# The choice of the expert interleaved with the normalisation, and the first mask read from TensorE's bank, in a transformer kernel on eight cores

## The chip, the cores and the metric

The kernel runs on the 8 cores of one Trainium2 chip. All cores run the same program. A pair of cores shares one batch of 512 tokens, and each core of a pair finishes half of them. The metric is the device time in microseconds (us) of the slowest core, as the median over executions.

## The reference, cut to what matters

The input has 4 batches of 512 tokens with 128 features. It goes through a block, through an attention by similarity of the normalised rows, and through the same block again. The part that the change touches is the second half of the block, the mixture of 4 experts:

```
def rmsnorm(x, w, eps=1e-06):
    return w * (x * rsqrt(mean(x * x) + eps))

def moe(x, gate_w, gate_b, W1, b1, W2, b2):
    logits = x @ gate_w.T + gate_b
    top = argmax(logits)
    onehot = one_hot(top, 4)
    h = relu(einsum('btd,ehd->bteh', x, W1) + b1)      # 4 experts, 512 hidden
    y = einsum('bteh,edh->bted', h, W2) + b2
    return einsum('btd,bte->btd', y, onehot)

x = x + mla_attention(rmsnorm(x, norm1_w), ...)
x = x + moe(rmsnorm(x, norm2_w), ...)
```

## The kernel before

The block is run in three passes of 256 tokens. Passes 0 and 1 are the two halves of the first block, of which each core of a pair computes all 512 tokens. Pass 2 (LAST in the code) is the second block for the core's own 256 tokens. Every engine walks over the same list of events, SCHEDULE, which is written out by hand as a string of letters (MERGE); each engine emits its part of an event, if it has one, in that order. So the order on an engine is fixed, and an instruction that waits holds up all behind it on its engine.

The chain of events at the change (CHAIN) is T_O, WO, T_X2, LOGIT, FROW, CHOSEN, split_x and four masks, one for each expert:

- LOGIT: TensorE multiplies by the gate's weights. VectorE (`choose`) scales, adds the bias, takes the maximum over 4 experts, compares (L1533), multiplies the result with a rank (L1539), takes the maximum again (L1531, the number of the chosen expert), compares again for the one-hot (L1533, 24 columns) and casts the number (L1536). The cast raises onehot_ready.
- FROW: TensorE spreads the factor of the normalisation over the partitions (L1028). VectorE (`norm2`, L1546) multiplies it in: n2T.
- CHOSEN: TensorE spreads the chosen number over the partitions (L997), ScalarE copies it from the bank to `chosen` (L742).
- split_x: VectorE splits n2T into a high and a low part (L1552, L1553).
- mask e: VectorE makes xe and xe_low, the two parts where the chosen number is that of expert e and zero elsewhere (L1565). mask_ready is raised by the second.
- T_OH: TensorE turns the one-hot (L1021), ScalarE copies it to ohT (L742). `own`: TensorE starts the sum of the output with the biases and what the idle experts would give (L1242), from ohT.
- HIDDEN0 to HIDDEN15: TensorE multiplies a quarter of an expert with the masked input, in three products (L934 high with xe, L935 high with xe_low, L936 low with xe); ScalarE applies relu (L892); `second` adds the result's product to the output (L1248).

In pass 2 the order of events is LOGIT, FROW, CHOSEN, split_x, mask 0, T_OH, mask 1, own, HIDDEN0, with nothing of another stage among them. In pass 0 and 1 they stand among other work: in pass 0 T_OH comes ahead of CHOSEN, and TensorE has two sums of the attention of pass 1 ahead of FROW and one behind it. In pass 1 they lie among the HIDDEN steps of pass 0 (HIDDEN11 to HIDDEN15), and T_OH comes just ahead of mask 0.

The banks of PSUM that these events use (`work0`, `work1` and, at times, half of a third pair, printed as `score`) are given out in turn by `work_banks`. WARM is a table of extra products (L1188) that TensorE makes ahead of some events, a fixed number of each: 6 ahead of CHOSEN in pass 2, 4 ahead of T_OUT1 of pass 1 (which stands behind `own` of pass 0), 6 ahead of HIDDEN14 of pass 0.

In the helper `then` VectorE raises a semaphore with an instruction and waits for it before the next one, which is how a result is read back by the same engine.

## Time and profile before

| what | us |
|---|---|
| median of 3 runs | 216.76 |
| the three runs | 216.87, 216.76, 215.28 |
| the profiled execution | 215.21 |
| its span (core 7, the slowest) | 213.5 |
| spans of the other cores | 209.4 to 213.2 |
| busy on core 7: TensorE | 181.2 (85%) |
| busy on core 7: VectorE | 118.5 (55%) |
| busy on core 7: ScalarE | 92.1 (43%) |

The span runs from the first to the last instruction of a core; the time of an execution also holds what lies around it. Busy shares are averages over the whole span, so they tell little of one stage. In the rows below PE is TensorE, DVE VectorE, ACT ScalarE. A row of the timeline gives the start in us from the span's start, the length in us, the engine, the line of the kernel, the operation, what it writes and reads, and in brackets how long the engine had been idle before it and what ended that. Products on TensorE are pipelined, so the length of one holds a part of the next. A row by stage gives the stretch, its length, the busy time of PE, PEld (weight loads), DVE, ACT and POOL with their counts, then the granted clock of TensorE as a share of full speed.

### The profile page before, as it was taken

What the parts mean: (1) busy time and instruction counts of PE and PEld (TensorE: products, weight loads), DVE (VectorE), ACT (ScalarE), POOL (GpSimd) and SP (SyncE); (2) the same over time, 40 slices, a digit from 0 to 9 for tenths busy, and PEclk for the clock granted to TensorE, in tenths of its full rate; (3) what the DMA queues carried; (4) which work ended last, traced back from release to release, by engine and by line L of the source; (5) the groups of instructions that cost most, each with busy time, mean ns of one, the idle gap of its engine ahead of it and who ended that gap; (6) DMA issues with size and microseconds to landing.
All of it is one profiled execution on the core that took longest, in us unless ns stands there. A gap on an engine that the chain in (4) does not pass through costs nothing. (4 is left out here: it accounts for less than half of the span.)

```text
span 213.5 us, 3879 instructions; the slowest of 8 cores (209.4 to 213.5 us)
## 1 busy us (share of the span) xinstructions
PE 181.2 (85%) x1387; PEld 118.5 (56%) x1387; DVE 118.5 (55%) x467; ACT 92.1 (43%) x173; POOL 52.0 (24%) x126
## 2 busy tenths in 40 slices
PE   2999798478986999899999999877898997677994
PEld 1543465223443445569979966644543645344994
DVE  4449498997877343442544136275779783136110
ACT  3052729300226569556536625221443637412452
POOL 7780001700323215400201021014000546620000
PEclk9999999758999699999999999999999999999799
DMA  2599000000000000000000000000000000000000
GB/s 61 119 185 297 18 0 0 2 0 5 0 0 0 3 0 5 0 3 0 0 3 2 0 3 0 0 0 3 0 0 2 2 3 0 3 0 0 3 0 25
DMA packets 3770, 3.97 MB, mean 19 GB/s; under 512 B 1572, under 2 KB 3240, under 8 KB 3496
## 3 DMA queue, kind: packets, MB, share of 16 engines
q1 hardware_dynamic: 3752, 3.74, 7.2%
q8 instruction: 11, 0.18, 0.3%
q14 instruction: 7, 0.06, 0.1%
HBM read 3.60 MB, written 0.13 MB: 17 GB/s over the span
## 5 line engine op out<-in xcount | busy, mean ns | idle before, releaser
L799 ACT ACTIVATE pT<-score 128x768 f32<-128x768 f32 (+2 forms) x40 | 30.4, 814 | 30.9 <-PE score L1230 30.9
L1248 PE MATMUL score<-w,hid 128*128 128x128 f32 x192 | 31.1, 286 | 0.5 <-ACT hid L892 0.2
L1463 DVE CUSTOM_DVE_ANT_0 score<-score,mask_q 128x128 f32<-128x128 f32 (+3 forms) x64 | 29.2, 522 | 3.7 <-PE score L1211 3.6
L1188 PE MATMUL work<-mask_q,ident_b 128*128 128x512 bf16 x99 | 28.6, 426 | 0.4 <-DVE own_rest L1348 0.4
L1248 PEld LDWEIGHTS score<-w,hid 128*128 128x128 f32 x192 | 26.1, 196 | 1.3 <-ACT hid L892 1.3
L892 ACT ACTIVATE hid<-work,b 128x256 f32<-128x256 f32 x38 | 17.9, 474 | 18.8 <-PE work L936 18.8
L668 POOL TENSOR_SCALAR_AFFINE_SELECT pT<-pT 128x256 f32<-128x256 f32 x32 | 13.0, 437 | 34.6 <-ACT pT L799 34.6
L1211 PE MATMUL score<-ks,qs 32*128 32x256 f32 (+3 forms) x96 | 16.6, 433 | 3.5 <-DVE row_max L1463 2.0
L1056 PE MATMUL work<-pT,v 128*32 128x256 f32 (+3 forms) x320 | 17.3, 343 | 2.3 <-POOL pT L668 1.2
L1463 DVE CUSTOM_DVE_ANT_0 score<-score,own_mask 128x512 f32<-128x512 f32 (+1 forms) x32 | 17.0, 588 | 3.9 <-PE score L1211 3.9
L688 POOL TENSOR_TENSOR pT<-pT,own_keep 128x128 int32<-128x128 int32 (+1 forms) x24 | 12.4, 547 | 25.7 <-ACT pT L799 25.7
L1188 PE MATMUL score<-mask_q,ident_b 128*128 128x512 bf16 x54 | 14.6, 385 | 4.3 <-DVE row_max L1463 4.2
L1188 PEld LDWEIGHTS work<-mask_q,ident_b 128*128 128x128 bf16 x99 | 10.1, 109 | 12.0 <-issue 5.0
L934 PE MATMUL work<-xe,w 128*128 128x256 f32 x38 | 14.5, 381 | 0.7 <-DVE xe_low L1565 0.7
L1211 PEld LDWEIGHTS score<-ks,qs 32*128 32x128 f32 x96 | 7.6, 192 | 13.2 <-issue 7.5
L1230 PE MATMUL score<-qs,ks 32*128 32x256 f32 (+3 forms) x160 | 11.7, 314 | 2.4 <-ACT pT L799 1.3
L1463 DVE DVE_READ_ACCUMULATOR2_ANT row_max<- 128x1 f32 x96 | 13.5, 140 | 0.0
L1565 DVE SCALAR_TENSOR_TENSOR xe<-chosen,n2T_high 128x256 fp32r<-128x256 bf16 x12 | 5.1, 425 | 14.9 <-PE work L936 11.4
L1056 PEld LDWEIGHTS work<-pT,v 128*32 128x32 f32 x320 | 8.5, 112 | 8.2 <-issue 1.6
L1230 PEld LDWEIGHTS score<-qs,ks 32*128 32x128 f32 x160 | 7.8, 189 | 7.8 <-issue 6.1
L935 PE MATMUL work<-xe_low,w 128*128 128x256 f32 x38 | 11.0, 289 | 0.0
L936 PE MATMUL work<-xe,w 128*128 128x256 f32 x38 | 10.9, 287 | 0.0
(247 smaller groups left out, 299.1 us busy)
## 6 DMA issues: line engine op xcount, KB each, us to landing
hid<-in_W1T SPq DMA_DIRECT2D x1, 1024.0 KB
w<-in_W2T SPq DMA_DIRECT2D x1, 1024.0 KB, 10.6
x_rows<-in_x SPq DMA_DIRECT2D x1, 256.0 KB, 2.9
cos<-in_cos SPq DMA_DIRECT2D x1, 256.0 KB, 3.9
turned_sin<-in_sin SPq DMA_DIRECT2D x2, 128.0 KB, 3.9
own_cos<-in_own_cos SPq DMA_DIRECT2D x1, 128.0 KB, 9.8
own_turned_sin<-in_own_sin SPq DMA_DIRECT2D x2, 64.0 KB, 9.4
pick_own<-in_pick_own SPq DMA_DIRECT2D x1, 128.0 KB, 8.5
```

Of the source, the lines that this page charges most:

```text
L668: ins = pool.affine_select(out=tile, in_=tile, compare_op=ALU.is_ge, fill=0.0, base=0, pattern=[[0, tile.shape[1]], [1, P]], channel_multi ...
L688: ins = pool.tensor_tensor(bits, bits, own_keep[:, 0:n, :].rearrange("p n q -> p (n q)").unsqueeze(1).to_broadcast([P, 2, n * STEP]), ALU. ...
L799: nc.scalar.activation(dst, src, ACT.Exp, scale=SCALE).then_inc(sc_free[i].sem, 1)
L892: nc.scalar.activation(hid[:, c % 4, 0:OWN], W[i][:, 0:OWN], ACT.Relu, bias=b1[:, c:c + 1])\
L934: pe.matmul(bank[:, 0:cols], high, x_high, start=True, stop=False)
L935: pe.matmul(bank[:, 0:cols], high, x_low, start=False, stop=False)
L1056: last = pe.matmul(bank[32 * j:32 * j + 32, q0:q0 + seen], v[:, col:col + 32], pT[:, g % 2, j, at:at + seen], start=(kt == 0 and g % 2 == ...
L1188: pe.matmul(bank[:, :], ident_b[:, :], mask_q[:, :], start=True, stop=True)
L1211: last = pe.matmul(SC[i][:, j, to:to + cols], q_rows[:, (first + qt) * P:(first + qt + 1) * P], k_rows[:, 0:cols], start=True, stop=True)
L1230: last = pe.matmul(SC[i][:, j, at:at + seen], k_rows[:, k0:k0 + P], q_rows[:, base + q0:base + OWN], start=True, stop=True)
L1248: last = pe.matmul(accum_y[:, t * P:(t + 1) * P], hid[:, c % 4, t * P:(t + 1) * P], w2[:, c, :], start=False, stop=(c == NCH - 1 and t == ...
L1463: ins = V_.tensor_tensor_reduce(SC[i][:, j, to:to + cols], SC[i][:, j, to:to + cols], masks[:, T - cols:T], 1.0, LOWEST, ALU.add, ALU.max, ...
```

## The change

In the new kernel VectorE's second maximum of the choice, the comparison for the one-hot and the cast move from `choose` into `norm2`, and the three wide operations n2T, n2T_high and n2T_low stand between them, one after each small one. `begun` raises the semaphore after an instruction and gives back the wait, which is then placed after the next instruction. `split_input` is gone (its event stays in the list and does nothing).

The first mask reads the chosen number from the bank that TensorE wrote, not from ScalarE's copy. ScalarE's copy moves to the event mask 0 and waits for mask_ready; mask 1 waits for the copy. `work_banks` keeps the bank of CHOSEN out of the turn until mask 0. A new signal, mask_high, is raised by the first of the two mask operations: TensorE's first product of a HIDDEN step waits for it, and the second product of the first step of an expert for mask_ready.

```diff
--- before.py
+++ after.py
@@ -239,6 +239,8 @@
             idle.append(N_WORK - 1)
         if event == SHARED_TO:
             idle.remove(N_WORK - 1)
+        if event[:2] == ("mask", 0):
+            idle.append(at["work", "CHOSEN", event[2]][0])
         if event[0] != "work":
             continue
         sums = [sums_of(event[2], g) + sums_of(event[2], g + 1) for g in range(0, NG, 2)]
@@ -250,7 +252,7 @@
         at[event] = bank, uses[bank]
         if any(event[1] in names[:-1] for names in sums):
             held = bank
-        else:
+        elif event[1] != "CHOSEN":
             idle.append(bank)
     return at
 
@@ -475,6 +477,7 @@
         base_ready = signal("base_ready")
         qk_ready = [signal(f"{s}_ready") for s in "qk"]
         onehot_ready = signal("onehot_ready", 1)
+        mask_high = signal("mask_high", NE)
         mask_ready = signal("mask_ready", NE)
         n2T_split = signal("n2T_split", 1)
         y_step = signal("y_step", NCH - 1)
@@ -811,6 +814,9 @@
                     nc.scalar.activation(of_expert(w1[:, 0, :], k).bitcast(F32R), of_expert(w1_high, k), ACT.Copy).then_inc(w1_rounded, 1)
                 elif what == "norm":
                     norm(item)
+                elif what == "mask" and k == 0:
+                    act.wait_ge(*mask_ready.at(item, 1))
+                    copy(item, "CHOSEN", chosen[:, :], half)
                 elif what == "mid_norm":
                     mid_norm(k)
                 elif what == "place":
@@ -843,8 +849,6 @@
                             act.wait_ge(tables, 16 * 4)
                         act.wait_ge(*filled(item, k))
                         nc.scalar.activation(ks[:, g, :].bitcast(F32R), W[i][:, :], ACT.Identity, bias=minus_at[:, 0:1]).then_inc(w_free[i].sem, 1)
-                elif k == "CHOSEN":
-                    copy(item, k, chosen[:, :], half)
                 elif k.startswith("T_U"):
                     copy(item, k, nT[:, T // 2 * int(k[3:]):T // 2 * (int(k[3:]) + 1)], half)
                 elif k.startswith("RROW"):
@@ -932,6 +936,8 @@
 
                 def emit(bank):
                     pe.matmul(bank[:, 0:cols], high, x_high, start=True, stop=False)
+                    if c % NC == 0:
+                        pe.wait_ge(*mask_ready.at(item, c // NC + 1))
                     pe.matmul(bank[:, 0:cols], high, x_low, start=False, stop=False)
                     return pe.matmul(bank[:, 0:cols], low, x_high, start=False, stop=True)
                 return emit
@@ -1174,7 +1180,7 @@
                 if item == 0 and c % NC == 0:
                     pe.wait_ge(w1_ready, c // NC + 1)
                     pe.wait_ge(w1_rounded, c // NC + 1)
-                pe.wait_ge(*mask_ready.at(item, c // NC + 1))
+                pe.wait_ge(*mask_high.at(item, c // NC + 1))
                 return hidden(item, c)
 
             def rows_of(p, j):
@@ -1283,6 +1289,11 @@
                 ins.then_inc(dve_step.sem, 1)
                 dve.wait_ge(*dve_step.at(0, next(steps)))
 
+            def begun(ins):
+
+                ins.then_inc(dve_step.sem, 1)
+                return dve_step.at(0, next(steps))
+
             def centered_weights():
 
                 dve.wait_ge(masks_ready, 2)
@@ -1527,44 +1538,48 @@
                 then(V_.tensor_tensor(scored, scored, gate_b[:, :].unsqueeze(1).to_broadcast([P, tiles, NE]), ALU.add))
                 if item:
                     dve.wait_ge(*filled(item - 1, "T_OH"))
-                for last in (False, True):
-                    then(V_.tensor_reduce(top[:, 0:tiles], scored, AX.X, ALU.max))
-                    copies = NPART if last else 1
-                    ins = V_.tensor_tensor(onehot[:, 0:tiles, 0:copies, :], scored.unsqueeze(2).to_broadcast([P, tiles, copies, NE]),
-                                           top[:, 0:tiles].unsqueeze(2).unsqueeze(3).to_broadcast([P, tiles, copies, NE]), ALU.is_equal)
-                    if last:
-                        V_.tensor_copy(choice[:, NOWN:NOWN + tiles], top[:, 0:tiles]).then_inc(onehot_ready.sem, 1)
-                    else:
-                        then(ins)
-                        then(V_.tensor_tensor(scored, onehot[:, 0:tiles, 0, :], rank[:, 0:tiles, :], ALU.mult))
+                then(V_.tensor_reduce(top[:, 0:tiles], scored, AX.X, ALU.max))
+
+            def at_top(item, copies):
+
+                scored = logit[:, 0:TILES, :]
+                return V_.tensor_tensor(onehot[:, 0:TILES, 0:copies, :], scored.unsqueeze(2).to_broadcast([P, TILES, copies, NE]),
+                                        top[:, 0:TILES].unsqueeze(2).unsqueeze(3).to_broadcast([P, TILES, copies, NE]), ALU.is_equal)
 
             def norm2(item):
 
-                i, cols = bank_of(item, "FROW"), OWN
+                i, cols, scored = bank_of(item, "FROW"), OWN, logit[:, 0:TILES, :]
+                equal = begun(at_top(item, 1))
                 dve.wait_ge(*filled(item, "FROW"))
                 dve.wait_ge(*read_out(item, "T_X2"))
                 V_.tensor_tensor(n2T[:, 0:cols], x2T[:, 0:cols], W[i][:, 0:cols], ALU.mult).then_inc(w_free[i].sem, 1)
-
-            def split_input(item):
+                dve.wait_ge(*equal)
+                ranked = begun(V_.tensor_tensor(scored, onehot[:, 0:TILES, 0, :], rank[:, 0:TILES, :], ALU.mult))
+                dve.wait_ge(*read_out(item, "FROW"))
+                high = begun(V_.tensor_scalar(n2T_high[:, 0:cols].bitcast(I32), n2T[:, 0:cols].bitcast(I32), high_bits[:, 0:1], None, ALU.bitwise_and))
+                dve.wait_ge(*ranked)
+                highest = begun(V_.tensor_reduce(top[:, 0:TILES], scored, AX.X, ALU.max))
+                dve.wait_ge(*high)
+                V_.tensor_tensor(n2T_low[:, 0:cols], n2T[:, 0:cols], n2T_high[:, 0:cols], ALU.subtract).then_inc(n2T_split.sem, 1)
+                dve.wait_ge(*highest)
+                at_top(item, NPART)
+                V_.tensor_copy(choice[:, NOWN:NOWN + TILES], top[:, 0:TILES]).then_inc(onehot_ready.sem, 1)
+
+            def mask(item, e):
 
                 cols = OWN
-                dve.wait_ge(*read_out(item, "FROW"))
-                then(V_.tensor_scalar(n2T_high[:, 0:cols].bitcast(I32), n2T[:, 0:cols].bitcast(I32), high_bits[:, 0:1], None, ALU.bitwise_and))
-                V_.tensor_tensor(n2T_low[:, 0:cols], n2T[:, 0:cols], n2T_high[:, 0:cols], ALU.subtract).then_inc(n2T_split.sem, 1)
-
-            def mask(item, e):
-
-                cols = OWN
+                expert = W[bank_of(item, "CHOSEN")][:, 0:cols] if e == 0 else chosen[:, 0:cols]
 
                 if e == 0:
+                    dve.wait_ge(*filled(item, "CHOSEN"))
+                    dve.wait_ge(*n2T_split.at(item, 1))
+                if e == 1:
                     dve.wait_ge(*read_out(item, "CHOSEN"))
-                    dve.wait_ge(*n2T_split.at(item, 1))
                 if e >= 2 or item:
                     dve.wait_ge(*(filled(item, f"HIDDEN{NC * (e - 1) - 1}") if e >= 2 else filled(item - 1, f"HIDDEN{NC * (e + 3) - 1}")))
-                for dst, part in ((xe, n2T_high), (xe_low, n2T_low)):
-                    ins = V_.scalar_tensor_tensor(out=dst[:, e % 2, 0:cols].bitcast(F32R), in0=chosen[:, 0:cols], scalar=float(NE - e), in1=part[:, 0:cols],
-                                                  op0=ALU.is_equal, op1=ALU.mult)
-                ins.then_inc(mask_ready.sem, 1)
+                for dst, part, made in ((xe, n2T_high, mask_high), (xe_low, n2T_low, mask_ready)):
+                    V_.scalar_tensor_tensor(out=dst[:, e % 2, 0:cols].bitcast(F32R), in0=expert, scalar=float(NE - e), in1=part[:, 0:cols],
+                                            op0=ALU.is_equal, op1=ALU.mult).then_inc(made.sem, 1)
 
             def finish(item):
 
@@ -1660,8 +1675,6 @@
                     attended(k)
                 elif what in ("split_q", "split_k"):
                     split(item, "qk".index(what[-1]))
-                elif what == "split_x":
-                    split_input(item)
                 elif what == "moments":
                     input_moments(item)
                 elif what == "norm":
```

VectorE in pass 2, from the first maximum of the choice to the first mask. In the names, `choice` holds the one-hot and the number, `top` the maximum, `work` is a bank. Before:

```order
L1531 TENSOR_REDUCE top<-logit 128x2 [waits w_full2,dve_step]
L1533 TENSOR_TENSOR choice<-logit,top 128x2x4 [waits dve_step]
L1539 TENSOR_TENSOR logit<-choice,rank 128x8 [waits dve_step]
L1531 TENSOR_REDUCE top<-logit 128x2 [waits dve_step]
L1533 TENSOR_TENSOR choice<-logit,top 128x24 [waits dve_step]
L1536 CAST choice<-top 128x2
L1546 TENSOR_TENSOR n2T<-x2T,work 128x256 [waits w_free0,w_full0]
L1552 TENSOR_SCALAR n2T_high<-n2T,high_bits 128x256 [waits w_free0]
L1553 TENSOR_TENSOR n2T_low<-n2T,n2T_high 128x256 [waits dve_step]
L1565 SCALAR_TENSOR_TENSOR xe<-chosen,n2T_high 128x256 [waits w_full2,n2T_split,w_free1]
L1565 SCALAR_TENSOR_TENSOR xe_low<-chosen,n2T_low 128x256
```

The same stretch in the new kernel:

```order
L1541 TENSOR_REDUCE top<-logit 128x2 [waits w_full0,dve_step]
L1546 TENSOR_TENSOR choice<-logit,top 128x2x4 [waits dve_step]
L1555 TENSOR_TENSOR n2T<-x2T,work 128x256 [waits w_free1,w_full1]
L1557 TENSOR_TENSOR logit<-choice,rank 128x8 [waits dve_step]
L1559 TENSOR_SCALAR n2T_high<-n2T,high_bits 128x256 [waits w_free1]
L1561 TENSOR_REDUCE top<-logit 128x2 [waits dve_step]
L1563 TENSOR_TENSOR n2T_low<-n2T,n2T_high 128x256 [waits dve_step]
L1546 TENSOR_TENSOR choice<-logit,top 128x24 [waits dve_step]
L1566 CAST choice<-top 128x2
L1581 SCALAR_TENSOR_TENSOR xe<-work,n2T_high 128x256 [waits w_full1,n2T_split,w_full0]
L1581 SCALAR_TENSOR_TENSOR xe_low<-work,n2T_low 128x256
```

The three wide operations moved from behind the cast to ahead of it, and the mask reads `work`. Pass 0 and 1 have the same order, and there n2T's wait for FROW's bank now stands ahead of the one-hot.

ScalarE in pass 2, from x2T to the first relu. `chosen` is the copy of the number, `ohT` that of the turned one-hot. Before:

```order
L742 ACTIVATE x2T<-work 128x256 [waits w_full0]
L742 ACTIVATE chosen<-work 128x256 [waits w_full1]
L742 ACTIVATE ohT<-work 26x128 [waits w_full0]
L892 ACTIVATE hid<-work,b 128x256 [waits y_step,w_full1]
L892 ACTIVATE hid<-work,b 128x256 [waits y_step,w_full0]
```

And in the new kernel:

```order
L745 ACTIVATE x2T<-work 128x256 [waits w_full1]
L745 ACTIVATE chosen<-work 128x256 [waits w_full0,mask_ready]
L745 ACTIVATE ohT<-work 26x128 [waits w_full1]
L896 ACTIVATE hid<-work,b 128x256 [waits y_step,w_full0]
L896 ACTIVATE hid<-work,b 128x256 [waits y_step,w_full1]
```

The order is the same; what is new is that the copy of `chosen` waits for mask_ready, and ohT stands behind it. The numbers of the banks (w_full0, w_full1) are swapped.

TensorE in pass 2, from the product for CHOSEN to the first HIDDEN step, in the new kernel (before, the order was the same, with mask_ready in the place of mask_high and no wait on the second product):

```order
L1003 MATMUL work<-ident_b,choice 128x128 [waits onehot_ready]
L1003 MATMUL work<-ident_b,choice 128x128
L1027 MATMUL work<-ident_b,choice 26x128 [waits onehot_ready,w_free1]
L1248 MATMUL score<-own,ohT 128x256 [waits w_free1,y_free]
L938 MATMUL work<-xe,w 128x256 [waits mask_high,w_free0]
L941 MATMUL work<-xe_low,w 128x256 [waits mask_ready]
L942 MATMUL work<-xe,w 128x256
```

The product of `own` (L1248) waits for w_free1, which ScalarE's copy of ohT raises, and stands ahead of HIDDEN0.

## Rows read from the trace of the kernel before

**Rows 1.** The cores: span and granted clock of TensorE.
```profile
core 0: 212.8 us, clock 0.965
...
core 7: 213.5 us, clock 0.960
```

**Rows 2.** Stages of core 7: busy us of each engine, granted clock, share of DMA, GB/s.
```profile
116.00:120.00 4.00, 4.00 (x36) 3.96 (x35) 1.23 (x6) 2.23 (x5) 0.00 (x0) 1.00 0.00 0
...
193.40:196.80 3.40, 1.89 (x13) 1.41 (x13) 2.10 (x6) 1.37 (x4) 0.00 (x0) 1.00 0.00 0
196.80:200.30 3.50, 3.50 (x19) 3.50 (x18) 0.76 (x2) 0.95 (x2) 0.00 (x0) 0.51 0.00 0
```

**Rows 3.** The same view of core 0.
```profile
196.80:200.30 3.50, 3.28 (x29) 3.28 (x29) 0.76 (x2) 1.96 (x5) 0.00 (x0) 1.00 0.00 0
```

**Rows 4.** Timeline of core 7, pass 2, from the first comparison to HIDDEN0.
```profile
192.06 0.17 DVE L1533 TENSOR_TENSOR choice<-logit,top 128x8 bf16<-128x8 f32 x1
192.27 0.17 DVE L1539 TENSOR_TENSOR logit<-choice,rank 128x8 f32<-128x8 bf16 x1
192.47 0.16 DVE L1531 TENSOR_REDUCE top<-logit 128x2 f32<-128x8 f32 x1
192.66 0.18 DVE L1533 TENSOR_TENSOR choice<-logit,top 128x24 bf16<-128x24 f32 x1
192.76 0.17 DVE L1536 CAST choice<-top 128x2 bf16<-128x2 f32 x1
192.83 0.42 DVE L1546 TENSOR_TENSOR n2T<-x2T,work 128x256 f32<-128x256 f32 x1
...
193.11 0.27 PE L997 MATMUL work<-ident_b,choice 128*128 128x128 bf16 x2
193.28 0.35 DVE L1552 TENSOR_SCALAR n2T_high<-n2T,high_bits 128x256 int32<-128x256 int32 x1
...
193.42 0.38 ACT L742 ACTIVATE chosen<-work 128x256 bf16<-128x256 f32 x1 [2.65 <-PE work L997]
193.67 0.43 DVE L1553 TENSOR_TENSOR n2T_low<-n2T,n2T_high 128x256 f32<-128x256 f32 x1
193.70 0.25 ACT L742 ACTIVATE ohT<-work 26x128 bf16<-26x128 bf16 x1
...
194.09 0.26 PE L1242 MATMUL score<-own,ohT 24*128 24x256 bf16 x1 [0.55 <-ACT ohT L742]
194.19 0.43 DVE L1565 SCALAR_TENSOR_TENSOR xe<-chosen,n2T_high 128x256 fp32r<-128x256 bf16 x1
194.53 0.42 DVE L1565 SCALAR_TENSOR_TENSOR xe_low<-chosen,n2T_low 128x256 fp32r<-128x256 bf16 x1
...
195.10 0.35 PE L934 MATMUL work<-xe,w 128*128 128x256 f32 x1 [0.74 <-DVE xe_low L1565]
```

**Rows 5.** Timeline of core 7, pass 0, from the cast to `own`.
```profile
89.26 0.17 DVE L1536 CAST choice<-top 128x2 bf16<-128x2 f32 x1
...
89.92 0.42 DVE L1546 TENSOR_TENSOR n2T<-x2T,work 128x256 f32<-128x256 f32 x1 [0.50 <-PE work L1028]
...
90.49 0.22 PE L1021 MATMUL work<-ident_b,choice 128*26 128x128 bf16 x1
...
91.08 0.25 ACT L742 ACTIVATE ohT<-work 26x128 bf16<-26x128 bf16 x1
...
91.46 0.28 PE L1242 MATMUL score<-own,ohT 24*128 24x256 bf16 x1
```

**Rows 6.** Timeline of core 7, pass 1, from FROW to CHOSEN.
```profile
104.70 0.60 PE L1028 MATMUL work<-ident,powout_b 128*128 128x128 f32 x4
...
105.73 0.17 DVE L1536 CAST choice<-top 128x2 bf16<-128x2 f32 x1
...
105.83 0.28 PE L936 MATMUL work<-xe,w 128*128 128x256 f32 x1
...
106.05 0.27 PE L997 MATMUL score<-ident_b,choice 128*128 128x128 bf16 x2
```

## The prediction

> **What bounds the kernel now.** I read the spans of the cores first: the slowest is core 7 with 213.5 us, core 0 has 212.8 [rows 1]. Then the busy time by stage on core 7: in the middle of the experts' stretch (116 to 120) TensorE is busy 4.00 of 4.00 us, so from the first HIDDEN step on a delay of TensorE in pass 0 or pass 1 is a delay of the program, unless TensorE idles later for something that was not delayed too [rows 2]. In the last pass nothing lies beside the choice of the expert: there TensorE, ScalarE and VectorE hand one thing to each other. Last I read the three places of the change in order of time.
>
> In the last pass [rows 4] the reader should see a chain on VectorE: small operations 0.17 us long, then the cast at 192.76, then three wide ones (n2T 192.83, n2T_high 193.28, n2T_low 193.67), then the first mask at 194.19, 0.09 after n2T_low ended. The cast releases TensorE's CHOSEN at 193.11, ScalarE copies it at 193.42 and had it ready at 193.80, 0.4 us before VectorE came to the mask. So before the change the copy was not the limit; VectorE was. TensorE's `own` product at 194.09 follows ScalarE's copy of ohT, and HIDDEN0 starts at 195.10, 0.15 after the second mask operation (194.53 + 0.42).
>
> In pass 0 [rows 5] the choice is done early (cast at 89.26), n2T waits until 89.92 for TensorE's L1028 product (FROW), and TensorE itself comes to T_OH only at 90.49. In pass 1 [rows 6] FROW comes from 104.70 + 0.60 = 105.30, the cast starts at 105.73, and TensorE, whose L936 started at 105.83, takes CHOSEN at 106.05: choice and TensorE meet there with almost no slack.
>
> **The change part by part.** *The interleaving.* No operation goes or comes; the three wide ones move ahead of the one-hot, into places where VectorE waited for its own previous result. How much room is there? An operation that depends on the last starts some 0.03 after its end. One that doesn't starts earlier: the cast 0.10 after the 24-column comparison, n2T 0.07 after the cast, xe_low 0.34 after xe although xe lasts 0.43 [rows 4]. So a wide operation costs about 0.34 where 0.1 was free. Last pass, worked out from these spacings: first comparison 192.06, n2T 192.15, product with rank 192.49, n2T_high 192.60 (0.45 behind n2T, as 192.83 to 193.28), second maximum 192.87, n2T_low 192.99 (0.39 behind n2T_high), second comparison 193.33, cast 193.43. Before it was 192.76: the choice is 0.67 late.
>
> *The mask from the bank.* CHOSEN's product starts 0.32 behind the cast, as in pass 1 (105.73 to 106.05) [rows 6]: 193.75, lasts 0.27, and 0.04 later (as ScalarE did at 193.42) the mask starts, at 194.06; xe_low 194.40 to 194.82. Before 194.95: the masks come 0.13 earlier. Reading the bank instead of the copy is priced at 0.00: n2T, which reads a bank, takes 0.42, n2T_low, which reads none, 0.43 [rows 4]; bounds -0.01 and +0.1 for each.
> The Trainium skill ("VectorE: DVE Perf Modes", section on the TRN2 errata) gives an operation that reads PSUM 62 cycles of 0.96 GHz more than one that reads SBUF, some 0.06 us; by that the masks would come 0.13 later and the sum would be 2.3. The rows named show no such difference.
>
> *ScalarE's order.* The copy of CHOSEN now waits for mask_ready, which is raised by the second mask operation, and it still stands ahead of the copy of ohT in the last pass. Behind it in ScalarE's queue: ohT; behind that `own` on TensorE, and behind `own`, in TensorE's order, HIDDEN0. So: copy of CHOSEN at 194.87, ohT 0.28 later as now (193.42 to 193.70) at 195.15, done 195.40, `own` 0.14 later (193.95 to 194.09) at 195.54, HIDDEN0 0.2 later (the product lasts 0.26; bounds 0.1 and 0.3) at 195.74. Before 195.10: **+0.64 in the last pass**. The saved hop and the early start on xe alone (mask_high) are lost behind this wait: HIDDEN0 could start by 194.65 for its masks. In pass 0 and 1 ohT is copied first and this cost doesn't arise; the copy of CHOSEN is due there only for HIDDEN1 or HIDDEN2 through its bank, which is held longer, and for mask 1. Both have room: nothing.
>
> *Pass 0.* n2T stands before the one-hot and still waits for FROW: it starts at 89.92 as now. From it 0.45 + 0.39 + 0.34 + 0.10 = 1.28 to the cast, 91.20 instead of 89.26. TensorE's T_OH goes from 90.49 to 91.5. TensorE then had to wait for a copy anyway, so only what is behind ohT counts: T_OH lasts 0.22, the copy starts 0.04 later at 91.76, before at 91.08 [rows 5]. `own` goes from 91.46 to 92.14, and T_OUT1 and HIDDEN0 behind it. The masks are ready by 92.7 and TensorE takes HIDDEN0 later than that either way. **+0.68.** Bounds 0.3 (if the wide operations pack closer) and 1.1.
>
> *Pass 1.* n2T at 105.34, cast 1.28 later at 106.62 instead of 105.73, CHOSEN 0.32 later at 106.94 instead of 106.05 [rows 6]: TensorE stands idle **+0.89** with everything behind it. The masks of pass 1 are not needed before HIDDEN0, over 4 us later, so nothing is won there. Bounds 0.5 and 1.3.
>
> Sum: 0.64 + 0.68 + 0.89 = 2.2 us, bounds 1.3 and 3.2. The profiled execution took 215.21 us with a span of 213.5, so 1.7 lie around the span; with the sum it would be 217.4. The median of the runs shown is 216.76, 1.5 above it, and the likeliest base for a new median: **216.76 + 2.2 = 219.0 us**. About 1% (2.2 us) is what a measurement of this kernel can tell from no change, and the forecast sits on that line.
>
> **Rivals.** *The clock costs more (220.2 us).* On core 7 the granted clock falls to 0.51 from 196.8 to 200.3, after a stretch in which TensorE was busy only 1.89 of 3.40 us; 0.51 is its lower level, 1.2 of 2.4 GHz [rows 2]. Core 0, with the same program, kept 1.00 there and did 29 products where core 7 did 19 [rows 3]. Such a stretch costs 3.5 x 0.49 = 1.7 us at most, 3.5 x (1 - 19/29) = 1.2 by the counts. The change makes TensorE idle longer just ahead of it. If core 0 falls too, it ends at 212.8 + 2.2 + 1.5 = 216.5, 0.8 above core 7's 215.7, and a fall in pass 0 or 1 would cost as much again: I take +1.2 on the forecast. Against it: the slow ones of the three runs shown may hold this already. Chance 0.17.
>
> *The stalls are absorbed (217.4 us, not slower).* If TensorE had over 0.7 us of idle time between the HIDDEN steps of pass 0 and the end of pass 1, waiting for something that is not delayed, the 0.68 and 0.89 would fill it, and only the last pass's 0.64 would stay: within 1%. Against it: 4.00 busy of 4.00 [rows 2], and everything VectorE and ScalarE do there comes from TensorE's own results. Chance 0.13.
>
> *The clock gives back (217.3 us).* The longer wait moves the slow stretch on to idle time or, on the slowest core, away: 219.0 - 1.7. It needs luck on all eight cores. Chance 0.07.
>
> *Operations of VectorE don't overlap (220.2 us).* If each of the moved operations holds VectorE for its whole duration, the cast of the last pass comes at 192.06 + 0.17 + 0.42 + 0.17 + 0.35 + 0.16 + 0.43 + 0.18 = 193.94, 0.5 later than worked out, and 0.4 later in pass 0 and 1: 2.2 + 1.3 = 3.5. Chance 0.07, since the 0.34 between xe and xe_low (0.43 long) speaks against it [rows 4].
> The Trainium skill ("VectorE: DVE Perf Modes", section "The DRAIN you can't avoid") states this rule: the next operation doesn't start before the pipeline of the last has emptied, and semaphores between chained ones cost nothing, which leaves no gaps to fill. The trace agrees with its direction and not with its size, by the same rows.
>
> *Faster.* It would need the one-hot undelayed and ScalarE's order harmless. Even with no delay of the one-hot, the last pass gives xe 193.42, xe_low 193.76 to 194.18, CHOSEN's copy 194.2, ohT 194.5, `own` 194.9, HIDDEN0 195.1: nothing won. Chance 0.04 for what I don't see.
>
> **How the numbers follow.** Forecast 0.52, of which a little over half lies beyond 1%; clock costs more 0.17 and no overlap 0.07, both slower; absorbed 0.13 and clock gives back 0.07, both within 1%; faster 0.04. Slower by over 1%: 0.28 + 0.17 + 0.07 = 0.52; within 1%: 0.24 + 0.13 + 0.07 = 0.44; faster 0.04. The range runs from 217.2, below the two cases at 217.3 and 217.4, to 221.0, above 220.2 with the wide ends of the stalls.
>
> **What would show it.** Right: in the last pass the cast some 1.37 us behind the first comparison (0.70 now); the first mask some 0.3 behind the start of CHOSEN's product; ohT copied after xe_low's end; `own` idle before it for over 1 us, waiting for ohT; HIDDEN0 following at once. In pass 0 T_OH waits for the cast; in pass 1 TensorE idles 0.8 us before CHOSEN. Wrong: an idle time before `own` of 0.6 as now, a cast in pass 1 by 106.0 relative to FROW's product at 104.70, or masks that take over 0.5 us each from the bank.

## The result, and the profile after

The new kernel takes 218.75 us (median of 6 runs, 217.47 to 219.13), the kernel before 216.02 (6 runs, 214.81 to 217.25). The ratio is 1.0107, with a 95% interval of 1.0074 to 1.0140: 1.6 to 3.0 us slower, where 2.2 was forecast. Executions in a second, slower state of the chip (5 in the experiments below, 4 of the kernel before) are left out of all figures.

The slowest core of the profiled execution is core 4 with 217.4 us; the others have 212.9 to 215.5 (before: [rows 1]). Spans and granted clock of two cores:

```profile
core 0: 213.2 us, clock 0.960
...
core 4: 217.4 us, clock 0.953
```

The last pass on core 4, from the first comparison to HIDDEN0, to be held against [rows 4]:

```profile
195.36 0.17 DVE L1546 TENSOR_TENSOR choice<-logit,top 128x8 bf16<-128x8 f32 x1
195.44 0.42 DVE L1555 TENSOR_TENSOR n2T<-x2T,work 128x256 f32<-128x256 f32 x1
...
195.90 0.35 DVE L1559 TENSOR_SCALAR n2T_high<-n2T,high_bits 128x256 int32<-128x256 int32 x1
...
196.28 0.43 DVE L1563 TENSOR_TENSOR n2T_low<-n2T,n2T_high 128x256 f32<-128x256 f32 x1
196.62 0.18 DVE L1546 TENSOR_TENSOR choice<-logit,top 128x24 bf16<-128x24 f32 x1
196.72 0.17 DVE L1566 CAST choice<-top 128x2 bf16<-128x2 f32 x1
196.94 0.28 PE L1003 MATMUL work<-ident_b,choice 128*128 128x128 bf16 x2 [0.37 <-DVE choice L1566]
...
197.26 0.42 DVE L1581 SCALAR_TENSOR_TENSOR xe<-work,n2T_high 128x256 fp32r<-128x256 f32 x1 [0.38 <-PE work L1003]
197.60 0.41 DVE L1581 SCALAR_TENSOR_TENSOR xe_low<-work,n2T_low 128x256 fp32r<-128x256 f32 x1
198.05 0.38 ACT L745 ACTIVATE chosen<-work 128x256 bf16<-128x256 f32 x1 [3.99 <-DVE xe_low L1581]
198.33 0.25 ACT L745 ACTIVATE ohT<-work 26x128 bf16<-26x128 bf16 x1
198.73 0.26 PE L1248 MATMUL score<-own,ohT 24*128 24x256 bf16 x1 [1.34 <-ACT ohT L745]
198.92 0.39 PE L938 MATMUL work<-xe,w 128*128 128x256 f32 x1
```

The cast comes 1.36 behind the first comparison (0.70 before). The masks follow TensorE's product without ScalarE between, and xe_low is done at 198.01. Then nothing moves but ScalarE: the copy of the number, the copy of ohT behind it, and `own`, idle 1.34 for ohT. HIDDEN0 starts 3.56 behind the first comparison; before it was 3.04.

Pass 0 on core 4, then pass 1 on the same core, to be held against [rows 5, 6]:

```profile
90.53 0.42 DVE L1555 TENSOR_TENSOR n2T<-x2T,work 128x256 f32<-128x256 f32 x1 [1.34 <-PE work L1034]
...
91.81 0.17 DVE L1566 CAST choice<-top 128x2 bf16<-128x2 f32 x1
...
92.12 0.22 PE L1027 MATMUL work<-ident_b,choice 128*26 128x128 bf16 x1 [0.84 <-DVE choice L1566]
...
92.74 0.26 PE L1248 MATMUL score<-own,ohT 24*128 24x256 bf16 x1 [0.18 <-ACT ohT L745]
...
93.95 0.36 PE L938 MATMUL score<-xe,w 128*128 128x256 f32 x1
...
105.78 0.60 PE L1034 MATMUL work<-ident,powout_b 128*128 128x128 f32 x4
...
106.42 0.42 DVE L1555 TENSOR_TENSOR n2T<-x2T,work 128x256 f32<-128x256 f32 x1
...
107.71 0.17 DVE L1566 CAST choice<-top 128x2 bf16<-128x2 f32 x1
...
108.02 0.27 PE L1003 MATMUL work<-ident_b,choice 128*128 128x128 bf16 x2 [0.83 <-DVE choice L1566]
```

In both passes TensorE now stands idle for the cast, 0.84 and 0.83 us, where before it came to T_OH or CHOSEN when the choice was done.

To compare kernels I measured three stages on every core: from the scaling of the gate's logits (L1523 before, L1534 after) to HIDDEN0 in pass 0, to CHOSEN's product in pass 1, and to HIDDEN0 in the last pass. They agree on the eight cores within 0.02 us. The stretches between pass 0's HIDDEN0 and pass 1's logits (11.57) and between CHOSEN and `own` in pass 1 (5.13) are the same in both kernels, and so is that from `own` of pass 1 to the logits of the last pass on the cores whose clock doesn't fall there (80.24 to 80.28 before, 80.27 to 80.29 after). So the stalls add up:

| us | pass 0 | pass 1 | last pass | sum |
|---|---|---|---|---|
| before | 5.25 | 1.61 | 3.62 | |
| after | 5.71 | 2.49 | 4.16 | |
| difference | +0.46 | +0.88 | +0.54 | +1.88 |

The rest is the clock. Mean over the 8 cores and the runs (82 of before, 6 of after), a core's time at the lower level, worked out as 2 x (1 - granted clock) x span, is 16.2 us before and 17.2 after. The 0.94 us more (before rounding) cost half as much where TensorE has work, an estimate of +0.5. So 1.88 + 0.5 = 2.4, and the mean span of a core rose from 212.67 to 214.90, by 2.2.

### The profile page after: what moved, and what is told of

Its sections match the earlier page's. It is cut to its first block and busy times, and to the rows that moved or that the text cites. A ratio compares the mean times of both kernels' runs of the same rounds, so it can differ in the third digit from the quotient of the medians.

```text
span 217.4 us, 3883 instructions; the slowest of 8 cores (212.9 to 217.4 us)
## 1 busy us (share of the span) xinstructions
PE 182.9 (84%) x1387; PEld 118.7 (55%) x1387; DVE 117.7 (54%) x467; ACT 92.3 (42%) x173; POOL 52.0 (24%) x126
## 5 line engine op out<-in xcount | busy, mean ns | idle before, releaser
L1194 PE MATMUL work<-mask_q,ident_b 128*128 128x512 bf16 x116 | 32.7, 418 | 0.4 <-DVE own_rest L1359 0.4
L896 ACT ACTIVATE hid<-work,b 128x256 f32<-128x256 f32 x36 | 17.0, 475 | 17.1 <-PE work L942 17.1
L1194 PEld LDWEIGHTS work<-mask_q,ident_b 128*128 128x128 bf16 x116 | 11.6, 108 | 14.1 <-issue 5.8
L1194 PE MATMUL score<-mask_q,ident_b 128*128 128x512 bf16 x37 | 10.4, 388 | 4.3 <-DVE row_max L1474 4.1
L938 PE MATMUL work<-xe,w 128*128 128x256 f32 x36 | 13.8, 383 | 0.0
L1581 DVE SCALAR_TENSOR_TENSOR xe<-chosen,n2T_high 128x256 fp32r<-128x256 bf16 x9 | 3.8, 424 | 14.5 <-PE work L942 11.4
L941 PE MATMUL work<-xe_low,w 128*128 128x256 f32 x36 | 10.4, 290 | 0.0
L942 PE MATMUL work<-xe,w 128*128 128x256 f32 x36 | 10.4, 289 | 0.0
```

Source lines behind the costliest of these rows:

```text
L896: nc.scalar.activation(hid[:, c % 4, 0:OWN], W[i][:, 0:OWN], ACT.Relu, bias=b1[:, c:c + 1])\
L938: pe.matmul(bank[:, 0:cols], high, x_high, start=True, stop=False)
L941: pe.matmul(bank[:, 0:cols], high, x_low, start=False, stop=False)
L1194: pe.matmul(bank[:, :], ident_b[:, :], mask_q[:, :], start=True, stop=True)
```

## The experiments

Stages in us as above; "ratio" is the time against the kernel before, with its 95% interval.

### ohT copied ahead of the number (e1)

```diff
 elif what == "mask" and k == 0:
+    if item == LAST:
+        copy(item, "T_OH", ohT[:, :], ...)
     act.wait_ge(*mask_ready.at(item, 1))
     copy(item, "CHOSEN", chosen[:, :], half)
...
-elif k == "T_OH":
+elif k == "T_OH" and item != LAST:
```

> The changed kernel, with one thing moved: in the last pass ScalarE copies ohT before it waits for mask_ready and copies CHOSEN. Theory (the last pass loses because ohT stands behind that wait): from the scaling of the logits to HIDDEN0's first product 3.25 us, against 3.62 before and 4.16 changed; pass 0 and 1 keep their +0.46 and +0.88 us. Against the kernel before about +1.0 us (ratio 1.005). Rival (the last pass loses because the one-hot is 0.67 us late): 4.0 us or more there, and +1.7 us in all.

Measured: last pass 3.73 (after: 4.16, expected: 3.25), `own` 0.90 earlier; ratio 1.0042 (1.0018 to 1.0067). The order on ScalarE is the cause for `own`, but HIDDEN0 gains 0.43, not 0.9. Core 7 of this kernel shows a second blocker:

```profile
197.14 0.27 ACT L745 ACTIVATE ohT<-work 26x128 bf16<-26x128 bf16 x1 [3.35 <-PE work L1029]
...
197.55 0.26 PE L1250 MATMUL score<-own,ohT 24*128 24x256 bf16 x1 [0.45 <-ACT ohT L745]
...
197.77 0.38 ACT L745 ACTIVATE chosen<-work 128x256 bf16<-128x256 f32 x1 [0.36 <-DVE xe_low L1583]
...
198.21 0.39 PE L940 MATMUL work<-xe,w 128*128 128x256 f32 x1 [0.39 <-ACT chosen L745]
```

HIDDEN0 waits for the copy of `chosen`. In the last pass only two banks are in turn, one holds the number and one the turned one-hot, and HIDDEN0's turn falls on the number's. That was so before the change too (ScalarE's waits in the listings: `chosen` and the first relu for w_full1 before, for w_full0 after), but there the bank was copied by 193.80 [rows 4]; now ScalarE begins the copy only after xe_low.

### Interleaving undone in all passes (e2), in pass 0 and 1 only (e3)

A function `in_turn` has the old order: the whole choice with its cast, then n2T, n2T_high, n2T_low.

```diff
-norm2(item)
+(in_turn if True else norm2)(item)
```

e3 has `item != LAST` in place of `True`.

> The changed kernel with the interleaving undone in all passes: the one-hot and the cast first, then n2T, n2T_high, n2T_low; the mask still reads the bank and ScalarE still waits for it. Theory (pass 0 and 1 lose by n2T's wait for FROW and the wide operations ahead of the one-hot): from the scaling of the logits to HIDDEN0 in pass 0 5.25 us, to CHOSEN in pass 1 1.61 us, both as before; the last pass gets worse, 4.4 us to HIDDEN0 (before 3.62), since the masks come as late as before and ohT still stands behind them. In all +0.8 us (ratio 1.004). Rival (what costs in pass 0 and 1 is the bank held longer, the changed turn of the banks and the second signal): 5.7 and 2.5 us stay, and the whole is +2 us or more.

> The changed kernel with the interleaving in the last pass alone. Theory: pass 0 5.25 us and pass 1 1.61 us as before, last pass 4.16 us as in the changed kernel: +0.5 us in all (ratio 1.0025). Rival of the banks: +1.9 us, as the changed kernel.

| us | pass 0 | pass 1 | last pass | ratio |
|---|---|---|---|---|
| e2 | 5.05 | 1.60 | 4.38 | 1.0020 (0.9996 to 1.0044) |
| e3 | 5.05 | 1.61 | 4.16 | 1.0008 (0.9985 to 1.0031) |

The stalls of pass 0 and 1 go with the interleaving. Pass 0 is 0.20 shorter than before the change, where 5.25 had been expected: there HIDDEN0 had waited for the masks, and these now come earlier. In the last pass the interleaving as such is worth 4.38 - 4.16 = 0.22, since there the masks are late next, not the cast. Core 7 before, pass 0, shows the bound that I had overlooked: xe_low ends at 92.32 + 0.42 = 92.74, and HIDDEN0 comes 0.15 later, as in the last pass, and 0.35 behind the start of TensorE's own products.

```profile
92.32 0.42 DVE L1565 SCALAR_TENSOR_TENSOR xe_low<-chosen,n2T_low 128x256 fp32r<-128x256 bf16 x1
...
92.54 0.38 PE L911 MATMUL work<-ident,oT_raw 128*128 128x128 f32 x2
...
92.89 0.36 PE L934 MATMUL work<-xe,w 128*128 128x256 f32 x1
```

In e2 on core 7 xe_low ends at 90.50, and HIDDEN0 follows TensorE's own products, 0.13 behind their start and 0.36 behind the masks:

```profile
90.09 0.41 DVE L1596 SCALAR_TENSOR_TENSOR xe_low<-work,n2T_low 128x256 fp32r<-128x256 f32 x1
...
90.73 0.38 PE L915 MATMUL work<-ident,oT_raw 128*128 128x128 f32 x2
90.86 0.36 PE L938 MATMUL score<-xe,w 128*128 128x256 f32 x1
```

### The two together (e4)

The edits of e1 and e2.

> The changed kernel with the interleaving undone in all passes and ohT copied first in the last pass: what is left of the change is the mask from the bank and the signal of the first mask operation. Theory: the masks start when VectorE is through with n2T_low, as before; HIDDEN0's first product at 3.31 us behind the scaling of the logits (before 3.62), its second at 3.64 (before 3.72), so -0.1 us in all: no difference that can be measured (ratio 0.9995). Rival (reading the bank is slower than reading the copy): each of the two mask operations over 0.5 us long and HIDDEN0 no earlier than before.

Measured: 5.05 / 1.60 / 3.95, `own` at 2.53, the earliest of all; ratio 1.0004 (0.9982 to 1.0025). HIDDEN0 of the last pass missed its 3.31 by 0.64. Core 4:

```profile
194.71 0.26 PE L1250 MATMUL score<-own,ohT 24*128 24x256 bf16 x1 [0.45 <-ACT ohT L745]
...
196.13 0.38 PE L940 MATMUL work<-xe,w 128*128 128x256 f32 x1 [1.16 <-ACT chosen L745]
```

Idle 1.16 behind `own`, for the same copy: the bank again.

### HIDDEN0 takes the other bank (e5)

e1 with the number's bank kept out of the turn until `own` in the last pass.

```diff
-if event[:2] == ("mask", 0):
+if event in (("mask", 0, 0), ("mask", 0, 1), ("own", 0, LAST)):
     idle.append(at["work", "CHOSEN", event[2]][0])
```

> The changed kernel with ohT copied first in the last pass and, new, with CHOSEN's bank given back one event later there, so that HIDDEN0 takes the other of the two banks. The run with ohT first alone left HIDDEN0 at 3.73 us behind the scaling of the logits, idle until ScalarE had copied CHOSEN. Theory (HIDDEN0 writes the bank that holds CHOSEN, so it waits for the copy behind the masks): with the other bank 3.27 us, right behind own (3.07), and its second product at 3.40; pass 0 and 1 stay at 5.71 and 2.49. Against the kernel before about +1.0 us (ratio 1.0045). Rival (the masks themselves, or their signals, set HIDDEN0): 3.7 us stays.

Measured: last pass 3.27 (e1: 3.73), ratio 1.0027 (1.0007 to 1.0048). With both blockers gone the last pass is 0.35 shorter than before the change; the bank was 0.46.

### All mended (e6), the same with one signal (e7), and e6 again

e6 is e5 with the old order in pass 0 and 1, and in the last pass n2T_low behind the cast, where nothing waits for it yet:

```diff
-V_.tensor_tensor(n2T_low[:, 0:cols], n2T[:, 0:cols], n2T_high[:, 0:cols], ALU.subtract).then_inc(n2T_split.sem, 1)
 dve.wait_ge(*highest)
 at_top(item, NPART)
 V_.tensor_copy(choice[:, NOWN:NOWN + TILES], top[:, 0:TILES]).then_inc(onehot_ready.sem, 1)
+V_.tensor_tensor(n2T_low[:, 0:cols], n2T[:, 0:cols], n2T_high[:, 0:cols], ALU.subtract).then_inc(n2T_split.sem, 1)
```

e7 takes mask_high away: HIDDEN0's first product waits for mask_ready again.

> The version to which the experiments point: pass 0 and 1 with the choice first, as before, and the mask from the bank; in the last pass n2T and n2T_high ahead of the one-hot but n2T_low behind the cast, ohT copied first, HIDDEN0 in the other bank. Theory: pass 0 5.05 us (before 5.25), pass 1 1.61; in the last pass the cast 1.7 us behind the scaling of the logits, the first mask at 2.25 and HIDDEN0 at 3.0 us (before 3.62): -0.8 us in all (ratio 0.996). Rival (what is won ahead of HIDDEN0 is lost again behind it, at the copy of CHOSEN or the second product): HIDDEN0 early, but its relu no earlier than before.

> The version with everything mended, but with one signal for both mask operations, as before the change. Theory: HIDDEN0's first product comes 0.15 us later (3.15 us behind the scaling of the logits instead of 3.0), the second at once behind it, so 0.1 us is lost in the last pass and 0.1 in pass 0: not to be told apart in the whole time (ratio to before 0.997). Rival: nothing changes even there, because own or the bank sets HIDDEN0.

> The version with everything mended once more, beside the kernel before with the extra products: is its gain of 0.9% the same on another chip and in other executions, and do its cores again keep 16.8 us from HIDDEN0 to the end? Theory: ratio 0.991 and 16.8 to 17.1 us on all cores. Rival (the earlier profile fell well by luck): cores at 18.4 us, ratio 0.995.

| us | pass 0 | pass 1 | last pass | ratio |
|---|---|---|---|---|
| e6 | 5.05 | 1.60 | 3.07 | 0.9906 (0.9881 to 0.9931) |
| e7 | 5.05 | 1.61 | 3.24 | 0.9914 (0.9889 to 0.9940) |
| e6 again | 5.05 | 1.60 | 3.07 | 0.9912 (0.9884 to 0.9940) |

e6 beats both kernels, by 2.0 us against before. Its last pass on core 7:

```profile
193.44 0.17 DVE L1567 CAST choice<-top 128x2 bf16<-128x2 f32 x1
193.51 0.42 DVE L1568 TENSOR_TENSOR n2T_low<-n2T,n2T_high 128x256 f32<-128x256 f32 x1
...
194.02 0.42 DVE L1598 SCALAR_TENSOR_TENSOR xe<-work,n2T_high 128x256 fp32r<-128x256 f32 x1
...
194.56 0.26 PE L1250 MATMUL score<-own,ohT 24*128 24x256 bf16 x1 [0.45 <-ACT ohT L745]
194.75 0.38 PE L940 MATMUL work<-xe,w 128*128 128x256 f32 x1
194.81 0.38 ACT L745 ACTIVATE chosen<-work 128x256 bf16<-128x256 f32 x1 [0.40 <-DVE xe_low L1598]
```

HIDDEN0 starts on xe, before the copy of the number has begun. The early start by mask_high is worth 0.17 at HIDDEN0 of the last pass, nothing in pass 0 (5.05 in both), and nothing that the times can tell (0.9906 or 0.9912 against 0.9914). But the three stages give only -0.20 - 0.01 - 0.55 = -0.76. The other half had to be looked for elsewhere.

### Extra products where TensorE waits (e8, e9)

e8 is the new kernel with 4 products (L1188 before) ahead of T_OH, e9 the kernel *before* with 3 ahead of HIDDEN0, both in the last pass. They are extra entries of WARM, nothing else.

```diff
-    ('work', 'T_O', 2): 1, ...
+    ('work', 'HIDDEN0', 2): 3, ('work', 'T_O', 2): 1, ...
```

> The changed kernel with four more of the extra products in the last pass, between CHOSEN's product and T_OH, where TensorE is idle while VectorE masks. Theory (a longer idle stretch of TensorE there lets the granted clock fall to its lower level on more cores, at some 1.5 us each): no core falls behind HIDDEN0, those cores take 16.8 us from HIDDEN0 to the end instead of 18.4, HIDDEN0 itself stays at 4.16 us; the whole time falls by up to 1 us against the changed kernel (ratio to before 1.006 instead of 1.011). Rival (the fall has nothing to do with this idle time): as many cores at 18.4 us as in the other runs, and +2.5 us against before.

> The kernel before the change, with three more of the extra products in the last pass between own and HIDDEN0, where TensorE idles 0.74 us while VectorE masks. Nothing else is changed, so the masks and HIDDEN0 come when they did (3.62 us behind the scaling of the logits, at most 0.1 later). Theory (the version with everything mended won over 1 us more than its 0.8 us of shorter waits because the granted clock no longer falls behind HIDDEN0): no core at 18.4 us from HIDDEN0 to the end, all near 16.8, and the whole -0.5 to -1.5 us against the kernel before (ratio 0.993 to 0.998). Rival (the fall comes whatever TensorE does in that gap, and the mended version's extra gain is elsewhere): some cores at 18.4 us, ratio 1.000 to 1.001.

Measured: e8 5.71 / 2.49 / 4.16, ratio 1.0082 (1.0056 to 1.0108). e9 5.25 / 1.61 / 3.54, ratio 0.9919 (0.9888 to 0.9950). Three products that nobody needs make the kernel before 1.75 us faster (its HIDDEN0 comes 0.08 earlier besides), about as much as all of e6. In the profiled executions the stretch from the last pass's HIDDEN0 to the end is 16.8 to 17.2 us on cores that keep the clock and 18.3 to 18.5 on those that don't: 4 of 8 cores lose it before [rows 2, 3], 3 after, all 8 in e2, e3 and e4, one in e1, and none in e5 to e9. Stages of core 1 of e9, then of core 0 of e8, with the columns of [rows 2]:

```profile
71.00:73.00 2.00, 2.00 (x19) 1.20 (x22) 1.13 (x5) 1.87 (x3) 0.27 (x1) 0.50 0.04 8
150.00:152.00 2.00, 2.00 (x11) 0.71 (x8) 1.86 (x5) 0.42 (x1) 0.00 (x0) 1.00 0.00 0
197.00:200.00 3.00, 3.00 (x28) 3.00 (x28) 0.76 (x2) 1.61 (x4) 0.00 (x0) 1.00 0.00 0
```

```profile
72.00:74.00 2.00, 2.00 (x22) 1.03 (x22) 1.33 (x5) 1.87 (x3) 0.76 (x3) 0.50 0.04 8
151.00:153.00 2.00, 2.00 (x4) 0.50 (x2) 1.63 (x4) 0.42 (x1) 0.00 (x0) 0.50 0.03 8
201.00:204.00 3.00, 3.00 (x29) 3.00 (x27) 0.76 (x2) 1.66 (x4) 0.00 (x0) 1.00 0.00 0
```

In the tail both are at full speed (28 and 29 products in 3 us). In the middle, at 150, e9 is at 1.00 and e8 at 0.50, though both cores fell at 71. So in the new kernel one fall is gone and another stays, which fits the 0.5 us that e8 gains on the new kernel against the 1.75 that e9 gains on the old. The 0.5 by itself isn't clear of noise: the two intervals, 1.0056 to 1.0108 and 1.0074 to 1.0140, overlap.

### A shift without idle time (e10)

e9 with 12 instead of 6 extra products ahead of HIDDEN14 of pass 0. TensorE is late by 1.28 us in pass 1, as with the stalls, but busy all the while.

```diff
-('work', 'HIDDEN14', 0): 6,
+('work', 'HIDDEN14', 0): 12,
```

> The kernel before with the three extra products ahead of HIDDEN0 of the last pass (ratio 0.992 to before in its own run), and six more ahead of HIDDEN14 of pass 0, where there are six already: 1.3 us of work of TensorE and no idle time, so that all behind it is later by about what pass 0 and 1 of the changed kernel lose (1.34). Theory (a delay in pass 0 or 1 puts the idle stretches behind it where the clock falls for cores that had their fall at 70 to 75 us): those cores fall again at 149 to 154 us and take 81.6 us from own of pass 1 to the logits of the last pass instead of 80.25; the whole is +1.3 +1.3 against the run with three products, ratio to before 1.003 to 1.005. Rival (the clock doesn't care for the shift, only for longer idle time): no such second fall, 80.25 us on those cores, ratio 0.998.

Measured: CHOSEN to `own` in pass 1 6.42 (5.13), the three stages as in e9, ratio 1.0055 (1.0031 to 1.0079), 0.0136 above e9's (measured on another chip): 2.9 us of the slowest core for 1.28 of work, and 2.1 in the mean span of a core (-1.3 and +0.75 in the table below). Core 0:

```profile
71.00:73.00 2.00, 2.00 (x18) 1.13 (x22) 1.30 (x5) 1.78 (x3) 0.46 (x2) 0.50 0.04 8
150.00:152.00 2.00, 2.00 (x4) 0.50 (x2) 1.57 (x4) 0.36 (x1) 0.00 (x0) 0.50 0.04 8
201.00:204.00 3.00, 3.00 (x29) 3.00 (x27) 0.49 (x2) 1.68 (x4) 0.00 (x0) 1.00 0.03 5
```

The fall at 150 is there, on 6 cores of 8, and all six had fallen at 71 as well; none of e9's cores has it (the 5 that fell at 71 or had no fall after 50 stay at full speed there, the other 3 fall around 140). The stretch from `own` of pass 1 to the last pass's logits takes 80.25 us without a fall (e9, 5 cores) and 81.57 with this one. No stall was added, so the fall doesn't need the idle time at the change; what e10 shares with the new kernel is that all behind comes 1.3 us later.

The profiled executions of all kernels agree. In the five kernels with this delay (after, e1, e5, e8, e10) all 15 cores that fell at about 71 fall again at 149 to 151. In the eight executions without it (before, e2, e3, e4, e6 twice, e7, e9) none of the 24 cores that fell at about 71 falls again between 100 and 190. Four of the five have the delay and not e10's added products, so it isn't the products either. (Whether a smaller shift does it too wasn't tried.)

### The account over all runs

For every kernel: the three stages and the added work against before; half the change of the time at the lower level, mean over all cores and runs; their sum; and the change of the mean span, against the runs of before on the same chip (of the new kernel: against all 82).

| kernel | stages | clock | sum | mean span |
|---|---|---|---|---|
| after | +1.88 | +0.5 | +2.4 | +2.2 |
| e1 | +1.45 | +0.3 | +1.7 | +1.25 |
| e2 | +0.56 | +0.7 | +1.2 | +1.3 |
| e3 | +0.34 | +0.35 | +0.7 | +0.9 |
| e4 | +0.13 | +0.4 | +0.5 | +0.6 |
| e5 | +0.98 | -0.5 | +0.5 | +0.2 |
| e6 | -0.76 | -0.75 | -1.5 | -1.6 |
| e7 | -0.58 | -0.75 | -1.3 | -1.5 |
| e8 | +1.88 | -0.25 | +1.6 | +1.3 |
| e9 | -0.08 | -1.45 | -1.5 | -1.3 |
| e10 | +1.19 | -0.2 | +1.0 | +0.75 |

Two terms give the change within 0.3 us everywhere but for e1, where the sum is 0.5 too large; for the small changes (e4, e5) that is no close check. The changes of the time at the lower level (13.3 us in e9, 14.6 in e6, 17.6 in e2) weigh, once halved, about as much as those of the stages.

## Why the prediction was right, and where its steps were not

*Pass 1.* +0.89 forecast, +0.88 measured; cast 1.29 behind n2T (106.42 to 107.71), idle 0.83 before CHOSEN. e2 and e3 take it away with the interleaving. The step held.

*Pass 0.* +0.68 forecast, +0.46 measured. The chain to `own` was right: it is 0.67 later, counted from the logits (3.83 before, 4.50 after). What failed is the step "TensorE takes HIDDEN0 later than that either way". Before the change HIDDEN0 waited for the masks (92.74 + 0.15), not for TensorE's order; `own` could slip by some 0.2 before it counted. e2 to e4 show the size: 0.20 won there once the delay is gone.

*The last pass.* +0.64 forecast, +0.54 measured. The blocker that was named, ScalarE's wait ahead of ohT, is real (e1). The term was 0.10 too large because CHOSEN's product comes 0.22 behind the cast there, not 0.32 as in pass 1. What the prediction missed is the bank: "HIDDEN0 could start by 194.65 for its masks" leaves out that HIDDEN0 writes the bank of the number and must wait for its copy. In the new kernel this second wait is hidden behind the first, so the sum didn't suffer; a reader who had mended the first alone would have got half (e1 3.73, e4 3.95, e5 3.27).

*The mask from the bank.* Priced at 0.00: measured 0.42 and 0.41 from the bank, 0.43 and 0.42 from the copy [rows 4]. By the cycle table of the Trainium skill ("VectorE: DVE Perf Modes", section on the TRN2 errata) an operation that reads PSUM pays 120 cycles besides its columns, against 58 from SBUF, which makes an estimate of 0.06 us more. The trace doesn't agree for these operations, which read one operand from the bank and one from SBUF, and the measurement decides.

*Operations overlap.* The rival without overlap had the cast 1.88 behind the first comparison; it is 1.36, against 1.37 forecast. n2T_low, 0.43 long, is followed after 0.34 [rows of after above]. The Trainium skill ("VectorE: DVE Perf Modes", section "The DRAIN you can't avoid") states that the next operation doesn't start until the pipeline is empty, but adds that one that is not held starts earlier. This rival took the first half alone; the 0.34 agrees with the second.

*The rivals on the clock.* "The clock costs more" (220.2) has the right sign and less than half the size: +0.5, not +1.2. Its place was wrong too. I looked for it just behind the longer wait of the last pass, but there 3 cores of the profiled execution fall after the change and 4 before. What grew lies in the stretch between: before, 3 cores fall around 140 and none later; after, 6 fall, at 149 (2 cores), 161 (2) or 178 (2, for twice as long). "The clock gives back" is wrong for the change as it stands, but e9 shows that the money was there: 1.75 us in the kernel before. "The stalls are absorbed" is refuted by the table of stages: nothing between HIDDEN0 of pass 0 and the last pass gives any of them back; only within pass 0 some 0.2 of the delay of `own` was absorbed.

*The total.* Stalls 1.88 instead of 2.2 and clock +0.5 instead of 0: two errors of opposite sign, so the 2.2 fits the measured 1.6 to 3.0 better than its steps do. That 219.0 comes within 0.25 us of 218.75 is luck besides: its base, 216.76 from three runs, lies 0.74 above the 216.02 of six, and the two medians of six differ by 2.7.

What stays open: which idle time decides for each core that the clock falls. e1 and e4 differ in the last pass by 0.2 us, and by the 1.3 us of delay ahead of it, and lose the clock there on 1 and on 8 cores of their profiled executions; a core's profile is one execution, and the eight cores of one are not independent.

## What to carry to other kernels

When a step on a serial chain is filled with independent work, ask for each pass what waits for the end of that chain: in pass 0 and 1 it was TensorE with other work in its queue, which paid the whole delay of the cast in pass 1 (0.88) and two thirds of that of `own` in pass 0 (0.46 of 0.67). When a copy is made to wait, follow both what stands behind it on its engine and who writes next into what it reads; with two buffers the second wait hides behind the first. And before a gain or loss of 1% is put down to an edit, add up the granted clock of all cores and runs: here a shift of 1.3 us cost 2.9 on the slowest core, and three useless products won 1.75.

## What the runs showed of the hardware that was not expected

- TensorE's granted clock is at its lower level, 0.50 (1.2 of 2.4 GHz), for stretches of some 3.4 us, or 7 at 178, beside one of 10 us or more around 40 to 50 that every core of every kernel here has. One in the middle or the last pass costs 1.0 to 1.6 us (80.25 to between 81.2 and 81.9; 16.8 to 18.4). A delay of 1.28 us in which TensorE was busy moved one to a place where it hadn't been (e10).
- VectorE reads a 128x256 f32 operand from a bank as fast as a bf16 one from SBUF (0.42 and 0.43).
- A product on TensorE starts 0.22 behind the cast that it waits for in the last pass and 0.31 in pass 0 and 1 (91.81 to 92.12, 107.71 to 108.02), so a hand-over read in one stage is not good to 0.1 us in another.
